# A graph attention layer: 76 instead of 21 tiles of node rows fetched by column copies

## What was changed

Tiles (0, 12) and (1, 12) are fetched by column copies in each chunk from 5 on; where the chunk's number leaves 1 when divided by 4, and in the last chunk, only (0, 12). That is 76 tiles, where it was 21. Each chunk copies seven batches of 32 columns for the chunks ahead, six on ScalarE behind its exponentials and one on VectorE between the two halves of the accumulation; four tile buffers are used where there were two. `add_cols` goes from the start of VectorE's chunk to behind the softmax chain and `make_near`, and TensorE's `bond_scores` of the next chunk goes from ahead of the weighted sums to behind them.

```diff
@@ -55,19 +55,29 @@
 BATCHES = (3, 2)
 ROW_SPAN, ROW_SHARE = 8, 5
 COL_G = 12
-COL_FIRST, COL_STEP = 7, 2
-COL_BUFS = 2
+COL_FIRST = 5
+COL_BUFS = 4
 COL_BATCH = 32
-COL_PART = P // COL_BATCH // COL_STEP
-assert COL_PART * COL_STEP * COL_BATCH == P and COL_G % 2 == 0
+COL_BATCHES = (6, 1)
+COL_ROUND = sum(COL_BATCHES)
 
 
 def col_tiles(c):
 
-    return [(0, COL_G)] if c >= COL_FIRST and (c - COL_FIRST) % COL_STEP == 0 and c < NCH - 1 else []
-
-
-COL_CHUNKS = [c for c in range(NCH) if col_tiles(c)]
+    if c < COL_FIRST:
+        return []
+    return [(j, COL_G) for j in range(1 if c % 4 == 1 or c == NCH - 1 else EPP)]
+
+
+def cols_upto(c):
+
+    return sum(len(col_tiles(i)) for i in range(c + 1))
+
+
+def col_batches_upto(c):
+
+    n = cols_upto(c) * P // COL_BATCH
+    return n - n // COL_ROUND, n // COL_ROUND
 
 
 def row_tiles(c):
...
@@ -448,6 +459,9 @@
                 offs[c:c + 1, o0:o1], engines=[mybir.EngineType.SP], min_val=0, max_val=(N - 1) * FH * 4,
                 skip_runtime_bounds_check_because="src and dst hold numbers of nodes")[1]
 
+        col_batches = [(c, j, r0) for c in range(NCH) for j, g in col_tiles(c) for r0 in range(0, P, COL_BATCH)]
+        assert len(col_batches) <= COL_ROUND * (NCH - COL_FIRST)
+
         def col_regs(c, o0, o1, which):
 
             return nc.values_load_multi_w_load_instructions(
...
@@ -814,14 +828,12 @@
 
             def load_cols(c):
 
-                n, part = divmod(c - COL_FIRST + 1 + COL_STEP, COL_STEP)
-                if not 0 <= n < len(COL_CHUNKS):
-                    return
-                if n >= COL_BUFS and part == 0:
-                    act.wait_ge(cols_added, n - COL_BUFS + 1)
-                cc = COL_CHUNKS[n]
-                for r0 in range(part * COL_PART * COL_BATCH, (part + 1) * COL_PART * COL_BATCH, COL_BATCH):
-                    for i, r in enumerate(col_regs(cc, r0, r0 + COL_BATCH, ENG.Activation), r0):
+                b0 = COL_ROUND * (c - COL_FIRST + 2)
+                for cc, j, r0 in col_batches[b0:b0 + COL_BATCHES[0]]:
+                    n = cols_upto(cc - 1) + j
+                    if n >= COL_BUFS:
+                        act.wait_ge(cols_added, n - COL_BUFS + 1)
+                    for i, r in enumerate(col_regs(cc, j * P + r0, j * P + r0 + COL_BATCH, ENG.Activation), r0):
                         copied = nc.scalar.activation(view(cols[0:HALF, n % COL_BUFS, 0, i:i + 1], [[P, H]]),
                                                       view(acc[CP:P, 0, bass.ds(r, 1)], [[NACC, H]]), ACT.Copy)
                     copied.then_inc(cols_ok, 1)
...
@@ -843,7 +855,8 @@
                 if c < NCH - 1:
                     for b in z_seen(c):
                         z_keep_halves(b)
-                load_cols(c)
+                if COL_FIRST - 2 <= c < NCH - 2:
+                    load_cols(c)
 
             def root_table():
...
@@ -957,7 +970,7 @@
                 if c:
                     pe.wait_ge(scores_ok, c)
                 if col_tiles(c):
-                    pe.wait_ge(cols_added, COL_CHUNKS.index(c) + 1)
+                    pe.wait_ge(cols_added, cols_upto(c))
                 for i in range(CG // 2):
                     m = mm(sT_ps, wpair[:, i, :, :].rearrange("p h g -> p (h g)"), bt[c % 2][:, i, :],
                            start=(i == 0), stop=False, skip_group_check=True)
...
@@ -1025,7 +1038,6 @@
                 if RAW <= c + 1 < NCH:
                     turn(c + 1, 0)
                     turn(c + 1, 1)
-                    bond_scores(c + 1)
                 pe.wait_ge(open_exp, c + 1)
                 mm(fb_ps, ones[0:1, 0:F1], fexp[:, :], start=True, stop=True).then_inc(open_all, 1)
                 pe.wait_ge(p_ok, c + 1)
...
@@ -1055,8 +1067,7 @@
                                    start=(j == 0), stop=(j == EPP - 1))
                     m.then_inc(sums_made, 1)
                 if c + 1 < NCH:
-                    if c + 1 < RAW:
-                        bond_scores(c + 1)
+                    bond_scores(c + 1)
                     near_scores(c + 1)
                 if RAW <= c + 1 < NCH:
                     turn(c + 1, 3)
...
@@ -1421,13 +1432,29 @@
 
             def add_cols(c):
 
-                j, g = col_tiles(c)[0]
-                n = COL_CHUNKS.index(c)
-                dve.wait_ge(bt_in[c % 2], 16 * (c // 2 + 1))
-                dve.wait_ge(cols_ok, (n + 1) * P // COL_BATCH)
-                step(v.tensor_copy(cols[HALF:F, n % COL_BUFS, 0, :], cols[0:HALF, n % COL_BUFS, 1, :]))
-                at = bt[c % 2][0:F, g // 2, j * P:(j + 1) * P]
-                v.tensor_tensor(at, at, cols[0:F, n % COL_BUFS, 0, :], ALU.add).then_inc(cols_added, 1)
+                if col_tiles(c):
+                    dve.wait_ge(bt_in[c % 2], 16 * (c // 2 + 1))
+                    dve.wait_ge(cols_ok, col_batches_upto(c)[0])
+                    dve.wait_ge(cols_dve_ok, col_batches_upto(c)[1])
+                for j, g in col_tiles(c):
+                    n = (cols_upto(c - 1) + j) % COL_BUFS
+                    step(v.tensor_copy(cols[HALF:F, n, 0, :], cols[0:HALF, n, 1, :]))
+                    at = bt[c % 2][0:F, g // 2, j * P:(j + 1) * P]
+                    v.tensor_tensor(at, at, cols[0:F, n, 0, :], ALU.add).then_inc(cols_added, 1)
+
+            def load_cols(c, i):
+
+                if c == COL_FIRST - 2:
+                    dve.wait_ge(cols_table_in, 32)
+                b0 = COL_ROUND * (c - COL_FIRST + 2) + COL_BATCHES[0] + i
+                for cc, j, r0 in col_batches[b0:b0 + 1]:
+                    n = cols_upto(cc - 1) + j
+                    if n >= COL_BUFS:
+                        dve.wait_ge(cols_added, n - COL_BUFS + 1)
+                    for i, r in enumerate(col_regs(cc, j * P + r0, j * P + r0 + COL_BATCH, ENG.DVE), r0):
+                        copied = v.tensor_copy(view(cols[0:HALF, n % COL_BUFS, 0, i:i + 1], [[P, H]]),
+                                               view(acc[CP:P, 0, bass.ds(r, 1)], [[NACC, H]]))
+                    copied.then_inc(cols_dve_ok, 1)
 
             def chunk(c):
...
@@ -1438,8 +1465,6 @@
                     make_e(c, NQ - 2)
                     make_e(c, NQ - 1)
                 else:
-                    if c + 1 < NCH and col_tiles(c + 1):
-                        add_cols(c + 1)
                     if c >= RAW:
                         make_e(c, NQ - 1)
                     for b in z_seen(c):
...
@@ -1508,6 +1533,7 @@
                     base += base_regs(c, 8, CG)
                 if c + 1 < NCH:
                     make_near(c + 1)
+                    add_cols(c + 1)
                 if c == NCH - 2:
                     dve.wait_ge(scaled_ok, c + 1)
                     make_onehot(c + 1)
...
@@ -1541,6 +1567,8 @@
                             also(added)
                         else:
                             added.then_inc(sums_added, 1)
+                    if i < COL_BATCHES[1] and COL_FIRST - 2 <= c < NCH - 2:
+                        load_cols(c, i)
                     if g1 == 8 and RAW <= c + 1 < NCH:
                         make_e(c + 1, 2 if c + 1 < NCH - 1 else 1)
             def closing():
```

More of the change, by code:

```diff
@@ L157, in gnn_kernel @@
         row_tile = sb("row_tile", [P, ROW_BUFS, FH])
-        cols = sb("cols", [P, 4, H, P])
+        cols = sb("cols", [P, COL_BUFS, H, P])
         raw_mv = sb("raw_mv", [P, 2, EPP, CG])
@@ L321, in gnn_kernel @@
         cols_ok = sem("cols_ok")
+        cols_dve_ok = sem("cols_dve_ok")
         cols_added = sem("cols_added")
```

## The computation

```python
h = jnp.maximum(_layernorm(x, axis=-1), 0.0)
h_edge = ((h[src] + edge_attr_64) @ W).reshape(-1, H, D)
el = jnp.einsum('ehd,hd->eh', h_edge, attn_l)
er = jnp.einsum('nhd,hd->nh', (h @ W).reshape(-1, H, D), attn_r)
s = el + er[dst]
s = jnp.where(s > 0, s, 0.2 * s)
ex = jnp.exp(s - segment_max(s, dst)[dst])
alpha = ex / segment_sum(ex, dst)[dst]
ft = segment_sum(h_edge * alpha[..., None], dst)
y = relu(batchnorm(ft.mean(axis=1)))     # over the nodes
return x + y
```

## The kernel as it stood

| what | value |
|---|---|
| median of 3 runs | 1982.68 us (1981.84 to 1983.19) |
| profiled execution | 1983.3 us, span 1981.6 us |
| POOL (GpSimd) busy | 1465.5 us, 74% |
| DVE (VectorE) busy | 1140.0 us, 58% |
| PE (TensorE) busy | 926.2 us, 47% |
| ACT (ScalarE) busy | 412.9 us, 21% |
| chain that ended last | POOL 71%, issue 23%, PE 2%, DVE 2% |
| granted TensorE clock, mean | 0.696 |

### Its profile

One profiled execution on the slowest core, in us unless ns is written; L12 is line 12 of the kernel. 1 busy time (PEld: TensorE's weight loads), 2 busy tenths in 40 slices (PEclk: granted clock), 3 DMA queues, 4 the chain that ended last, 5 costly groups with the idle time before them and its releaser, 6 DMA issues.

```text
span 1981.6 us, 25091 instructions
## 1 busy us (share of the span) xinstructions
PE 926.2 (47%) x6252; PEld 666.4 (34%) x6252; DVE 1140.0 (58%) x3283; ACT 412.9 (21%) x2927; POOL 1465.5 (74%) x1558
## 2 busy tenths in 40 slices
PE   3537535544553454344534543554355335534455
PEld 2425423432342233233322332333233223322344
DVE  7878656555655565556545554555465546555565
ACT  3420111311221122112211221122113111311102
POOL 7777777777777777777777777777777777777771
PEclk9758766666766677667766776676667766666766
DMA  8634322232223222222322232223222322232235
GB/s 234 174 82 125 93 60 60 61 93 60 61 65 88 61 61 73 80 61 60 88 66 60 61 93 60 60 61 92 61 60 60 93 60 60 61 93 60 61 69 135
DMA packets 72959, 156.70 MB, mean 79 GB/s; under 512 B 28756, under 2 KB 33376, under 8 KB 66160
## 3 DMA queue, kind: packets, MB, share of 16 engines
q1 hardware_dynamic: 22162, 99.02, 14.9%
q0 software_dynamic: 49536, 52.31, 13.5%
q10 hardware_dynamic: 1112, 3.73, 0.7%
HBM read 143.71 MB, written 9.80 MB: 77 GB/s over the span
## 4 chain that ended last, share of the span: by engine, by line
POOL 71%; issue 23%; PE 2%; DVE 2%; DMA 1%; ACT 0%; ACTq 0%; SPq 0%; DVEq 0%; POOLq 0%
POOL work L681 71%; PE p_s L930 1%; DMA h_tab<-acc 1%; PE pt L919 0%; DMA acc<-in_x 0%; DVE acc L1230 0%; DVE acc L1228 0%; POOL er_run L695 0%; PE po L1053 0%; PE pt L1112 0%; DVE acc L1237 0%; PE po L1112 0%; DMA work<-h_tab,srcI 0%; DVE work L1214 0%; DVE acc L1534 0%
## 5 line engine op out<-in xcount | busy, mean ns | idle before, releaser
L681 POOL DMA_INDIRECT work<-h_tab,srcI x1477 | 1394.7, 944 | 450.2 <-issue 450.2
L1178 DVE COPY elh<-work 128x16 f32<-128x16 f32 x196 | 37.0, 189 | 698.1 <-DMA work<-h_tab,srcI 697.3
L990 PE MATMUL p_s<-ident,elh 128*32 128x128 f32 x196 | 51.1, 415 | 744.2 <-DVE elh L1178 744.2
L825 ACT ACTIVATE cols<-acc 32x2 f32 x2688 | 298.9, 201 | 136.4 <-issue 136.4
L1053 PE MATMUL po<-scaled,work 128*65 128x64 f32 x3104 | 258.0, 262 | 79.2 <-issue 76.2
L1053 PEld LDWEIGHTS po<-scaled,work 128*65 128x65 f32 x3104 | 252.6, 178 | 89.5 <-issue 88.6
L990 PEld LDWEIGHTS p_s<-ident,elh 128*32 128x32 f32 x196 | 25.9, 156 | 755.2 <-DVE elh L1178 751.1
L838 ACT ACTIVATE fexp<-fdif 1x2 f32<-1x2 f32 x49 | 9.9, 203 | 1206.1 <-DVEq L1134 1206.1
L962 PE MATMUL p_s<-work,wpair 128*32 128x256 f32 x784 | 231.0, 460 | 14.1 <-DVE p_r L1452 12.5
L952 PE MATMUL pt<-ident,work 128*128 128x128 f32 x784 | 158.7, 355 | 55.8 <-DVE work L1183 54.8
L1534 DVE TENSOR_TENSOR acc<-acc,po 65x64 f32 x776 | 168.4, 217 | 27.4 <-DVE acc L1534 1.5
(11 more groups left out here) (214 smaller groups left out, 967.7 us busy)
## 6 DMA issues: line engine op xcount, KB each, us to landing
work<-in_ea_t SPq DMA_DIRECT2D x49, 1024.0 KB, 6.0
ohT_i<-in_dst_n SPq DMA_DIRECT2D x49, 512.0 KB
work<-h_tab,srcI POOLq DMA_INDIRECT x1477, 2.4
acc<-hT_tab SPq DMA_DIRECT2D x2, 1562.5 KB, 14.2
h_tab<-acc SPq DMA_DIRECT2D x1, 2887.5 KB
work<-in_x SPq DMA_DIRECT2D x1, 2800.0 KB
out<-work SPq DMA_DIRECT2D x5, 448.0 KB
acc<-in_x ACTq DMA_DIRECT2D x3, 672.0 KB
```

The costliest lines, as they stand in the source:

```text
L681: pool.indirect_dma_start(out=row, out_offset=None, in_=x if c < RAW else h_tab, in_offset=bass.IndirectOffsetOnAxis(ap=srcI[:, c, j, g:g ...
L825: copied = nc.scalar.activation(view(cols[0:HALF, n % COL_BUFS, 0, i:i + 1], [[P, H]]), view(acc[CP:P, 0, bass.ds(r, 1)], [[NACC, H]]), AC ...
L990: m = mm(sT_ps[:, j * P:(j + 1) * P], elh[:, c % 2, j, :, :].rearrange("p h g -> p (h g)"), ident[:, :], start=False, stop=True, skip_grou ...
```

## Forecast, written ahead of the run

GpSimd's indirect gathers, 1.249 us each, were taken to bound the kernel; 55 fewer save 68.7 us, the added work fitting under them: 1982.7 - 68.7 = 1914 us. Predicted 1915 us, range 1908 to 1938.

## Timing with the edit

The edit saved 3.3% of the run time.

| | before | after |
|---|---|---|
| median | 1982.89 us (8 runs) | 1916.5 us (1914.9 to 1918.2, 8 runs) |
| ratio | | 0.9666, 95% interval 0.9656 to 0.9677 |
| profiled execution | 1983.3 us, span 1981.6 | 1915.41 us, span 1913.7 |
| gathers of `h_tab` | 1,477 | 1,422 |
| first to last of them, start to start | 95.16 to 1938.81: 1843.65 us | 95.60 to 1870.40: 1774.80 us |

The kernel is 66.4 us faster. The page after: its engines (busy us, share of the span, instructions), its chain that ended last, and the groups that answer to the rows of before, in the columns of the earlier trace rows.

The account below looks back on a forecast made before the run.

Parts of the forecast that it names:

- What bounds the kernel: GpSimd's stream of indirect gathers: 1,477 at 944 ns plus issue idle, 1.249 us each, released by no other engine.
- The sum: On GpSimd's path, 55 tiles fewer at 1.249 us each: 68.7 us less, coming through whole.
- The additions fit on ScalarE, barely: Six batches a chunk on ScalarE end 36.5 us after the exponential, within 37.5; floor about 34.6 us, nearly full, not binding.
- The additions fit on VectorE: One batch on VectorE after the accumulation's first half: at most 8.4 us of the 14.2 us free a chunk.
- The order is free: Bond scores go behind the sums on TensorE, which has room before the next gathered scores; no cost expected.
- The way to slower: ScalarE's back-to-back batches cost 1 us more each, floor 40.6 us, kernel near 2035 us; chance of slower 0.05.

## Afterwards

### Why the prediction was right

I predicted 1915 us, 1908 to 1938; it took 1916.5.

- **What bounds the kernel.** I named GpSimd's stream of gathers at 1.249 us each, released by nothing but issue. The cause of the result is that this stream lost 55 gathers: it shrank from 1843.65 to 1774.80 us, 68.9 us, and the whole execution by 66.4. With those 55 gathers put back into the changed kernel, all copies still made, it took 1983.43 us, the time of before. The Trainium skill's page "DMA: Bandwidth & Descriptors", section "SWDGE vs HWDGE vs iDMA", says that descriptors of a DMA issued from GpSimd are computed by software on that engine. The trace agrees in that a gather occupies GpSimd for 944 ns; what fills these, and the 305 ns to the next, no run here shows.
- **The sum.** I forecast 55 x 1.249 = 68.7 us, against 66.4 by the medians. In the traces the stream gave the full 68.9 us, and the span 67.9: the first gather started 0.4 us later and the tail was 0.5 us longer. The other 1.5 us are scatter between executions: the profiled one took 1915.41 us after the change, 1.1 us under the median, and 1983.3 before it, 0.4 us over.
- **The additions fit on ScalarE, barely.** I read from a pair of batches of 32 copies that six would end 36.5 us after the exponential, against a period of 37.5 at least, with a floor of 34.6 us. They ended after 36.0, with 1.06 us of wait left in that chunk, and the floor was 33.5. That it was tight is shown by giving ScalarE the seventh batch too: 39.2 us a chunk, GpSimd held up by 84.0 us in all, and 1991.68 us, slower than before the change. ScalarE at 54% busy looked far from full; the register loads ahead of each batch, about 2 us in which it counts as idle, are most of the difference: ScalarE idled 494.1 us ahead of copies, waiting for no other engine.
- **The additions fit on VectorE.** I allowed 8.4 us for its batch. It took (179.1 + 105.4) / 43 = 6.6 us a chunk, in a stretch where VectorE had been waiting for gathers.
- **The order is free.** I said that TensorE has room for the bond scores behind the sums. With the bond scores moved there and the additions moved behind the softmax chain, and nothing else changed, the kernel before took 1982.28 us, ratio 0.9997 (0.9988 to 1.0007).
- **The way to slower did not come.** I had feared that batches back to back cost 1 us more each. They kept the period of the pair that I read: 5.48 us from the first batch's start to the second's, 3.51 us of copies and 1.97 us of gap.
- **Contention with VectorE does not show.** The Trainium skill's "GPSIMD Engine Reference", section "Key points", says that GpSimd shares its SBUF interfaces with VectorE and names contention with VectorE instructions in a 2-port mode or with two SBUF inputs. VectorE's busy time rose by 208 us, and the gather's mean stayed at 944 ns; the 166 gathers that lie under VectorE's copies for over half of their time took 943.8 ns. Most of what was added are those copies, which have one input, so for instructions with two this shows little.
- **What stays open.** With the 55 gathers left out and no copies in their place the kernel took 1912.87 us, 3.6 us less than the change, each of its four runs below each of the change's eight, so a small cost of the change is likely. It is not in the streams, which were equal (1774.6 and 1774.8 us). The tail was 1.8 us longer with the change, and 1.0 us of that lies in the last chunk's weighted sums, whose last 24 matmuls took 223 ns without the copies and 315 with them (medians), at a mean granted clock of 0.73 and 0.59. With the new order alone, and with the gathers put back, they took 223 ns as well, so neither the order nor the copies slow them in every case, and why the clock was lower there stays open.

### What to carry to other kernels

Where one engine issues the same instruction back to back and bounds the kernel, the cost of one is duration plus gap. Each instruction taken away was worth that here (68.9 us for 55), and it stops where the next engine's period per round is reached. So work out that engine's period per round from its timeline, gaps and register loads included, rather than from its busy share: here an engine at 54% busy had about 4 us left in a round of 38, and one more batch of 5.6 us cost 75 us. Put the work that you add at the places where the other engines wait for the bounding one.

### What the runs showed of the hardware

The copies of 32x2 elements last 201 ns each on ScalarE but follow each other about every 107 ns (32 in 3.51 us); on VectorE they last 194 ns on average and follow about every 130 (24 in 3.20 us). Loading 32 registers for a batch held ScalarE about 1.97 us between batches and VectorE 2.39 us ahead of the first copy, so a third of a batch is not copying.

TensorE's granted clock moved with the order, at no cost while the gathers bound the kernel. Windows of the changed kernel, and of the kernel before with the new order alone (us; busy time and instructions of each engine; mean granted clock as a share of 2.4 GHz, 0.5 being the lower level of 1.2 GHz; DMA share; GB/s):

```profile
200.00:1000.00 800.00, 389.30 (x2649) 293.41 (x2649) 561.28 (x2120) 483.80 (x4216) 604.64 (x641) 0.65 0.26 72
1000.00:1800.00 800.00, 374.89 (x2541) 281.88 (x2541) 553.18 (x2113) 476.07 (x4148) 604.95 (x641) 0.64 0.26 70
```

```profile
200.00:1000.00 800.00, 375.57 (x2535) 283.33 (x2533) 444.09 (x1335) 166.56 (x1364) 604.88 (x641) 0.64 0.28 71
1000.00:1800.00 800.00, 359.58 (x2435) 269.36 (x2435) 435.81 (x1306) 165.71 (x1361) 604.65 (x642) 0.63 0.28 68
```

In the same stretches the kernel before had 0.68 twice. The order alone brings the lower mean, without the copies, and its time is that of before. GpSimd's busy time is the same in all of them, 604.6 to 605.0 us in 800.
